# The third group's gate products and sigmoids placed in the prologue of a layer kernel

### What does this kernel compute?

```python
# 1: gated recurrence (scan along the sequence)
forget = sigmoid(x @ W_f.T + b_f);  inp = sigmoid(x @ W_i.T + b_i)
total  = forget + inp + EPS
candidate = x @ W_h.T + b_h
new_info  = (inp / total) * candidate
x1 = x + scan(forget / total, new_info, cond)
# 2: experts
shared = mean_e (silu(x1 @ s_w1[e].T) * (x1 @ s_w3[e].T)) @ s_w2[e].T
s      = sigmoid([x1, cond] @ W_router.T);  top2 of (s + router_bias) -> gates
routed = sum_e (gelu(x1 @ r_w1[e].T) @ r_w2[e].T) * gates[:, e]
x2 = x1 + (shared + routed) / 4
# 3 and 4: a linear layer with a low-rank part per sequence and gelu; a mask
x3 = x2 + gelu(x2 @ (W + low-rank).T + bias);  out = x3 * (1 + mask)
```

### Which lines change?

Group 2's three gate products go into the prologue, behind those of group 1, where 11 of the 14 `keep_clock` products stood. So that both groups' products have banks of their own, group 1 takes `bank[3]`, `bank[4]`, `ACC` and group 2 `bank[0]`, `LINEAR`, `ROUTE`; group 0's router product moves from `ROUTE` to `bank[0]`. Group 2's sigmoids stand behind group 1's, before the first scores, and write to `forget[0]` and `out_sb`; its candidates go to `hidden`. With that the table load for them in step 0 falls away. On DVE `candidates(2)` moves up behind `compare(0)`, and group 0's choice runs through to `gates_out(0)` before `shared(0, 1)`. The load of the x chunk of group 2 moves ahead of the expert weights.

```diff
-        SECOND_GATES = (bank[0], LINEAR, ACC)
+        EARLY_GATES = ((bank[3], bank[4], ACC), (bank[0], LINEAR, ROUTE))
+        FIRST_ROUTE = bank[0]
...
+        def inp_of(g):
+            return out_sb if g == 2 else inp
+
+        def cand_of(g):
+            return hidden if g == 2 else inp_cand
+
+        def route_bank(g):
+            return ROUTE if g else FIRST_ROUTE
...
             sp.dma_start(lin_and_margin[:], wlT).then_inc(consts_loaded, 16)
+            load_x(2)
             sp.dma_start(w_raw[:, W1:W3, :], s1T).then_inc(s1_loaded, 16)
...
-            load_x(2)
             load_lowrank(1)
...
             sigmoids(1)
+            sigmoids(2)
             scores(0)
...
-                if g + 2 < GROUPS:
+                if 1 <= g < GROUPS - 2:
                     load_table("sigmoid_and_others")
                     sigmoids(g + 2)
...
             def first_step():
                 turn_scores(0)
                 compare(0)
+                candidates(2)
                 shared(0, 0)
                 count(0)
-                shared(0, 1)
                 divisors(0)
                 chosen_gates(0)
+                gates_out(0)
+                shared(0, 1)
                 shared(0, 2)
-                gates_out(0)
                 first_x1_low()
                 shared(0, 3)
                 routed_low()
                 normalize(1)
                 suffix_product(1)
-                candidates(2)
                 expert(0, 0)
...
                 if g == 1:
-                    pe.wait_ge((w_eff_ready, w_eff_ready, inp_cand_ready)[n], 1)
-                elif g >= 2 and n == 0:
+                    pe.wait_ge((half_cand, half_forget, inp_cand_ready)[n], 1)
+                elif g == 2:
+                    pe.wait_ge((w_eff_ready, w_eff_ready, route_cond_ready)[n], 1)
...
                 if h == 0 and s == 1:
-                    pe.wait_ge(half_cand, 1)
-                    pe.wait_ge(half_forget, 1)
+                    pe.wait_ge(forget_ready, 2)
+                    pe.wait_ge(inp_ready, 2)
...
             def first_shared(s):
-                pe.wait_ge(*((forget_ready, 2) if s == 2 else (h_shared_ready, 1)))
+                pe.wait_ge(*((score_rows_ready, 1) if s == 2 else (h_shared_ready, 1)))
...
                 pe.wait_ge(x1_ready, g + 1)
                 if g >= 1:
                     pe.wait_ge(score_rows_ready, g)
+                    pe.wait_ge(inp_cand_ready, 3)
+                else:
+                    pe.wait_ge(forget_ready, 3)
...
-                if g + 2 < GROUPS:
+                if 1 <= g < GROUPS - 2:
                     gates_pre(g + 2)
                 shared_down(g, 2)
...
             gates_pre(1)
-            pe.wait_ge(route_cond_ready, 1)
-            keep_clock(2)
-            pe.wait_ge(half_cum, 1)
-            keep_clock(6)
-            pe.wait_ge(half_scaled, 1)
-            keep_clock(6)
+            gates_pre(2)
+            pe.wait_ge(forget_ready, 1)
+            keep_clock(3, bank[1])
             first_shared_half(0, 0)
```

More of the change, by code:

```diff
@@ L140, in build @@
         FIRST_GATES = ((bank[4], bank[0], bank[3]), (bank[1], bank[2], ACC))
-        SECOND_GATES = (bank[0], LINEAR, ACC)
+        EARLY_GATES = ((bank[3], bank[4], ACC), (bank[0], LINEAR, ROUTE))
+        FIRST_ROUTE = bank[0]
         def gate_banks(g):
-            return SECOND_GATES if g == 1 else GATE_BANKS
+            return EARLY_GATES[g - 1] if g < 3 else GATE_BANKS
+        def inp_of(g):
[4 more added lines that the diff above has]
+            return ROUTE if g else FIRST_ROUTE
         UP = (bank[2], bank[3], bank[4], bank[0], bank[1], bank[2], bank[3], bank[4])
@@ L292, in sigmoids @@
                 act.wait_ge(gates_mm, 3 * g + 2)
-                act.wait_ge(inp_cand_ready, g)
-                nc.scalar.activation(inp[:], gate_banks(g)[1][:], ACT.Sigmoid, bias=biases[:, 1:2]).then_inc(inp_ready, 1)
+                if g != 2:
+                    act.wait_ge(inp_cand_ready, g)
+                nc.scalar.activation(inp_of(g)[:], gate_banks(g)[1][:], ACT.Sigmoid, bias=biases[:, 1:2]).then_inc(inp_ready, 1)
             def first_logs(h):
@@ L331, in scores @@
                     act.wait_ge(score_ready, g)
-                nc.scalar.activation(score_rows[:], ROUTE[:, 0:S], ACT.Sigmoid, bias=route_cond[:, g:g + 1])\
+                nc.scalar.activation(score_rows[:], route_bank(g)[:, 0:S], ACT.Sigmoid, bias=route_cond[:, g:g + 1])\
                     .then_inc(score_rows_ready, 1)
@@ L471, in new_infos @@
                     pool.wait_ge(gate_step, GATE_STEPS * (g - 1) + KEPT_STEP)
-                nc.gpsimd.tensor_tensor(new_info[:], inp_cand[:], inv_sum[:], ALU.mult).then_inc(new_info_ready, 1)
+                nc.gpsimd.tensor_tensor(new_info[:], cand_of(g)[:], inv_sum[:], ALU.mult).then_inc(new_info_ready, 1)
             def scale(g):
@@ L498, in gate_total @@
                 pool.wait_ge(x1_ready, g)
-                nc.gpsimd.tensor_tensor(gate_sum[:], forget[g % 2][:], inp[:], ALU.add).then_inc(gate_sum_ready, 1)
+                nc.gpsimd.tensor_tensor(gate_sum[:], forget[g % 2][:], inp_of(g)[:], ALU.add).then_inc(gate_sum_ready, 1)
             def first_low(g):
@@ L607, in candidates @@
                 dve.wait_ge(inp_ready, g + 1)
-                dve.wait_ge(new_info_ready, g)
-                nc.vector.scalar_tensor_tensor(inp_cand[:], gate_banks(g)[2][:], biases[:, 2:3], inp[:], ALU.add, ALU.mult)\
+                if g == 2:
+                    dve.wait_ge(x1_ready, 1)
+                else:
+                    dve.wait_ge(new_info_ready, g)
+                nc.vector.scalar_tensor_tensor(cand_of(g)[:], gate_banks(g)[2][:], biases[:, 2:3], inp_of(g)[:],
+                                               ALU.add, ALU.mult)\
                     .then_inc(inp_cand_ready, 1)
@@ L921, in split_product, with keep_clock @@
                 return nc.tensor.matmul(out, w_hi[:, w, :], lo, start=False, stop=True)
-            def keep_clock(n):
+            def keep_clock(n, out=ROUTE):
                 for _ in range(n):
-                    nc.tensor.matmul(ROUTE[:, 0:128], ones[:], ones[:], start=True, stop=True)
+                    nc.tensor.matmul(out[:, 0:128], ones[:], ones[:], start=True, stop=True)
             def gate_waits(g, n):
                 if g == 1:
-                    pe.wait_ge((w_eff_ready, w_eff_ready, inp_cand_ready)[n], 1)
-                elif g >= 2 and n == 0:
+                    pe.wait_ge((half_cand, half_forget, inp_cand_ready)[n], 1)
+                elif g == 2:
+                    pe.wait_ge((w_eff_ready, w_eff_ready, route_cond_ready)[n], 1)
+                elif n == 0:
                     pe.wait_ge(h_shared_ready, SU * (g - 2) + 2)
-                elif g >= 2 and n == 1:
+                elif n == 1:
                     pe.wait_ge(silu_ready, SU * (g - 2) + 3)
-                elif g >= 2:
+                else:
                     pe.wait_ge(h_shared_ready, SU * (g - 2) + 3)
@@ L964, in lowrank @@
                     pe.wait_ge(h_gated_ready, E * (g - 1) + 4)
+                if g == 1:
+                    pe.wait_ge(inp_ready, 3)
                 if g >= 2:
@@ L1033, in route @@
                     pe.wait_ge(score_rows_ready, g)
+                    pe.wait_ge(inp_cand_ready, 3)
+                else:
+                    pe.wait_ge(forget_ready, 3)
                 for j in range(GB):
-                    last = nc.tensor.matmul(ROUTE[j * TILE:(j + 1) * TILE, 0:S], router[:, 0, :], x1[g % 2][:, j * S:(j + 1) * S],
+                    last = nc.tensor.matmul(route_bank(g)[j * TILE:(j + 1) * TILE, 0:S], router[:, 0, :], x1[g % 2][:, j * S:(j + 1) * S],
                                             start=True, stop=True, tile_position=(0, j * TILE))
@@ L1042, in up @@
                     pe.wait_ge(x1_lo_ready, 1)
-                last_group = g + 2 >= GROUPS
+                no_gates = g == 0 or g + 2 >= GROUPS
                 if e == 0:
@@ L1048, in up @@
                 elif e == 2:
-                    pe.wait_ge(*((h_shared_ready, SU * g + 2) if last_group else (forget_ready, g + 3)))
+                    pe.wait_ge(*((h_shared_ready, SU * g + 2) if no_gates else (forget_ready, g + 3)))
                 elif e == 3:
-                    pe.wait_ge(*((silu_ready, SU * g + 3) if last_group else (inp_ready, g + 3)))
+                    pe.wait_ge(*((silu_ready, SU * g + 3) if no_gates else (inp_ready, g + 3)))
                 elif e == 4:
-                    pe.wait_ge(*((h_shared_ready, SU * g + 3) if last_group else (inp_cand_ready, g + 3)))
+                    pe.wait_ge(*((h_shared_ready, SU * g + 3) if no_gates else (inp_cand_ready, g + 3)))
                 else:
```

### Where does the old version spend its time?

How to read it: one execution, slowest core, us unless ns; L and a number is a source line. 1 busy time by engine, 2 the same in 40 slices (tenths; PEclk the granted TensorE clock), 3 DMA queues, 4 the chain that set the end, 5 groups by cost and what they waited for, 6 DMA issues and landing times.

```text
span 221.0 us, 3044 instructions
## 1 busy us (share of the span) xinstructions
PE 213.1 (96%) x900; PEld 145.3 (66%) x900; DVE 183.2 (83%) x383; ACT 176.0 (80%) x299; POOL 54.3 (25%) x48
## 2 busy tenths in 40 slices
PE   8899999999989899999999999999999999999993
PEld 8676465485756667676766767677767855675762
DVE  3796979998899968988889878989789796993684
ACT  2896998948879688996899788996799747954872
POOL 0002063322450225321260225321260225100100
PEclk9999999999999999999999999999999999999999
DMA  6990064005500256002910256003810157004801
GB/s 193 320 331 9 13 254 156 0 1 191 202 0 0 72 155 246 0 0 89 320 64 0 54 170 248 3 0 89 317 63 3 54 119 299 0 3 124 317 25 70
DMA packets 10128, 25.27 MB, mean 114 GB/s; under 512 B 1408, under 2 KB 3456, under 8 KB 9984
## 3 DMA queue, kind: packets, MB, share of 16 engines
q1 hardware_dynamic: 9680, 24.81, 32.9%
q10 hardware_dynamic: 432, 0.27, 0.4%
HBM read 22.45 MB, written 2.62 MB: 113 GB/s over the span
## 4 chain that ended last, share of the span: by engine, by line
PE 37%; ACT 23%; DVE 15%; issue 9%; DMA 9%; POOL 3%; SPq 2%; DVEq 0%; POOLq 0%; ACTq 0%
ACT L276 7%; ACT gated_hi L369 6%; DMA gates<-gate_dram 5%; PE bank L1028 5%; PE bank L1074 5%; DMA gate_dram<-gate_T 4%; PE bank L925 4%; ACT bank L356 3%; PE bank L919 3%; PE bank L921 3%; PE bank L920 3%; PE bank L973 3%; POOL x_decay L486 3%; DVE scaled_cum L597 2%; DVE h_gated L689 2%
## 5 line engine op out<-in xcount | busy, mean ns | idle before, releaser
L919 PE MATMUL bank<-x_hi,w_hi 128*128 128x512 f32 x105 | 54.8, 522 | 0.0
L276 ACT ACT_TABLE_LOAD x39 | 50.0, 1283 | 1.4 <-PEq L1207 0.7
L689 DVE TENSOR_TENSOR h_gated<-bank,gates 128x512 f32<-128x512 f32 x56 | 37.3, 682 | 6.8 <-DMA gates<-gate_dram 4.2
L920 PE MATMUL bank<-x_hi,w_lo 128*128 128x512 f32 x105 | 41.1, 392 | 0.0
L921 PE MATMUL bank<-x_lo,w_hi 128*128 128x512 f32 x105 | 41.1, 391 | 0.0
L356 ACT ACTIVATE bank<-bank 128x512 f32<-128x512 f32 x56 | 32.4, 581 | 9.5 <-PE bank L921 8.7
L1028 PE MATMUL bank<-h_shared,w_down 128*128 128x512 f32 x64 | 30.0, 593 | 0.2 <-DVE h_shared L679 0.2
L1074 PE MATMUL bank<-h_gated,w_down 128*128 128x512 f32 x58 | 29.5, 595 | 0.4 <-DVE h_gated L689 0.4
L919 PEld LDWEIGHTS bank<-x_hi,w_hi 128*128 128x128 f32 x105 | 19.7, 188 | 12.8 <-issue 9.3
L920 PEld LDWEIGHTS bank<-x_hi,w_lo 128*128 128x128 f32 x105 | 19.8, 188 | 10.4 <-issue 7.7
L679 DVE SCALAR_TENSOR_TENSOR h_shared<-silu,bank 128x512 f32<-128x512 f32 x32 | 21.8, 680 | 4.2 <-ACT silu L345 3.9
(11 more groups left out here) (151 smaller groups left out, 385.1 us busy)
## 6 DMA issues: line engine op xcount, KB each, us to landing
gates<-gate_dram SPq DMA_DIRECT2D x32, 512.0 KB, 5.7
out_T<-out_sb SPq DMA_DIRECT2D x7, 256.0 KB, 2.0
x_all<-in_xT SPq DMA_DIRECT2D x1, 1280.0 KB, 9.8
u_in<-in_uD SPq DMA_DIRECT2D x8, 128.0 KB, 3.1
x_all<-in_xT SPq DMA_DIRECT2D x3, 256.0 KB, 4.1
w_raw<-in_r1T SPq DMA_DIRECT2D x1, 512.0 KB, 6.3
w_down<-in_r2T SPq DMA_DIRECT2D x1, 512.0 KB, 7.9
gate_dram<-gate_T SPq DMA_DIRECT2D x8, 64.0 KB
```

The lines of the kernel that those rows point to most:

```text
L276: nc.scalar.preload_act_table_set(name)
L689: tt(h_gated[k % NH][:], UP[e][:], gates[g % 2][:, e * N:(e + 1) * N], ALU.mult).then_inc(h_gated_ready, 1)
L919: nc.tensor.matmul(out, w_hi[:, w, :], hi, start=True, stop=False)
L920: nc.tensor.matmul(out, w_lo[:, w, :], hi, start=False, stop=False)
```

### What were the times without the change?

| what | before |
|---|---|
| time, median of 3 runs | 222.27 us (221.84 to 222.94) |
| time of the profiled execution | 222.84 us |
| its span | 221.0 us |
| PE busy | 213.1 us (96%) |
| DVE busy | 183.2 us (83%) |
| ACT busy | 176.0 us (80%) |
| ACT table loads | 39, 50.0 us together, 1283 ns each |
| granted TensorE clock, mean | 0.999 |
| chain that ended last | PE 37%, ACT 23%, DVE 15%, issue 9%, DMA 9%, POOL 3% |

### What was predicted before the run?

The prediction took PE to bound the kernel where the change acts; of 2.6 us removed there, 1.7 us was to come through with DVE pacing step 0: 222.3 - 1.7 = 220.6 us, range 219.7 to 222.4.

### What happened to the run time?

The edit hardly moved the run time (-0.35%).

The changed kernel took 221.75 us (median of 15 runs, 220.87 to 222.27) where the kernel before took 222.35 us (median of 15). The ratio is 0.9965, with a 95% interval of 0.9948 to 0.9982: faster by about 0.8 us, a little under half of what was forecast. The ratio is formed over the runs and not from the two medians, which lie 0.6 us apart. The profiled execution took 221.11 us, its span is 219.3 us.

A forecast was written before the change was run, and what follows sets the result against it.

The forecast's parts named there:

- the 1.7 us forecast: Whole kernel: gain expected in step 0 with DVE setting its pace, kept by later steps, 222.3 - 1.7 = 220.6 us.
- PE bounds step 0 before the change: Prologue to group 2's gate products: the chain of waits lies on PE; removing those products takes 2.6 us off it.
- The prologue gets up to 0.3 us shorter: Prologue: added products replace 3.12 us of filler while x1 is awaited; group 1's can start earlier; 0.3 us at most.
- The first routed product starts at 27.4 instead of 29.66 us, 2.2 us gained: PE, step 0: routed weights' split still ends about 27.2 us, so the first routed product starts 2.2 us earlier.
- The rest of the 2.6 us: PE, step 0: not all 2.6 us comes through, since PE, its gates gone, waits for later products from DVE.
- The choice put first delays the products behind the first shared one (`h_shared`) by 1 to 1.5 us: DVE, step 0: the choice before the second shared product makes those behind it 1 to 1.5 us later; PE waits.
- The spread gates should just be there, and the experts' first gated product (`h_gated`) starts near 29.9 instead of 31.63 us, 1.7 us gained: DVE, step 0: candidates and their wait leave, spread gates come about 1 us earlier; first gated expert output gains 1.7 us.
- DVE then sets the pace of step 0, and later steps keep the gain: DVE, not PE, paces step 0, 1.7 us gained; later steps, unchanged and bound by PE, keep it.
- The clock falls while PE idles: First 5 to 8 us of routed products at 1.2 GHz: about 223.8 us; slower by over 0.5% given 9%.

### Why was the prediction half right?

**Main cause of the outcome.** The kernel became 0.8 us faster (ratio 0.9965) because 2.6 us of gate products left PE at a place where PE was the limit. Put back alone in the changed kernel, they return the time to that of before (222.92 us, ratio 0.9998). It was only 0.8 us and not the 1.7 us forecast, because just behind PE stood a second limit: the choice of experts, its store to DRAM, its reload, and DVE. With the gates filled early from the input x, without waiting for the choice (so that the experts are weighted with other numbers), and the choice put back to its old order, the changed kernel reached step 1 1.69 us earlier than before instead of 0.77, and took 220.62 us (ratio 0.9896). The kernel before, with its gates filled early too, took 222.48 us, so that between these two the change, without its new order of the choice, is worth 1.9 us, and 1.72 us at step 1.

Point by point (figures with a plus sign are us from DVE's first transposition of scores; step 1 is reached when DVE starts the fourth group's candidates):

- *PE bounds step 0 before the change.* Right. Filling the gates early in the kernel before left the candidates of step 1 where they were (+35.02 against +34.99 us), and the chain of waits runs along PE without a break from 17.94 to 53.63 us.
- *The prologue gets up to 0.3 us shorter.* No gain can be told. From the first sigmoid to the first transposition of scores it is 12.54 us before, 12.43 us with the change, 12.44 us in the kernel before with only the choice reordered, and 12.84 us in the changed kernel with the old order. DVE's chain to x1 sets that stretch; PE's products only replaced filler in it.
- *The first routed product starts at 27.4 instead of 29.66 us, 2.2 us gained.* The place was right (27.21 us). 29.66 was read from the chain of waits, where a piece begins at the end of the piece before it; in PE's own timeline the same product began at 29.10 us, with a record of 0.79 us against 0.50 us after the change. By its end it came 2.2 us earlier (29.89 and 27.71 us), of which 0.3 us is the whole trace's earlier zero: the change gained 1.9 us there. The rest of the 2.6 us went mostly into PE's waits between the `shared_down` products, as the prediction said it would.
- *The choice put first delays the products behind the first shared one (`h_shared`) by 1 to 1.5 us.* Right for the second, a little under-sized: it came 1.6 us later (+5.12 against +3.48 us). The fourth came only 0.3 us later (+6.88 against +6.60 us). What the forecast missed is who pays. It made the last silu wait 1.11 us, where it waits 0.18 us with the old order. With it the log and exp, the gelu table and DVE's normalisation came later, the last by 0.9 us (+9.19 against +8.33 us).
- *The spread gates should just be there, and the experts' first gated product (`h_gated`) starts near 29.9 instead of 31.63 us, 1.7 us gained.* This is the step that failed. The product started at 30.52 us. The store was issued at 23.68 us, the loads at 26.18, and the quickest took 4.2 us: 30.38 us. Before the change the same sum was 27.39 + 4.1 = 31.5 us, 0.1 us ahead of the product's start at 31.63. So the gates had no slack to spare, and what the loads moved up (0.9 us, +7.72 against +8.63) was all that the product could gain (0.8 us, +12.06 against +12.87). With the gates filled early the product started 0.54 us sooner. The prediction never added issue and landing.
- *DVE then sets the pace of step 0, and later steps keep the gain.* DVE does set the pace, and it lost some of it on the way. The copy of 0.16 us into `carry` took 0.77 us while GpSimd was in a product, and the decay scan behind it started only 0.2 us earlier than before (+14.08 against +14.27). PE, which had more in hand, was still 1.2 us ahead at the small product of `u_in` and `v_in` (+20.83 against +22.03). Then its next product waited 0.34 us for `w_lo` from DVE, and the lead fell to 0.8 us (+21.86 against +22.66), which is what step 1 shows. DVE's two `w_lo` products took 2.11 us there (2.27 us before), starting 0.3 us behind a GpSimd product; in the kernel with PE's products put back, where they came ahead of it, they took 1.28 us. No run takes this wait away alone, so its share of the missing gain is read from the rows and not shown by an experiment. After step 1 nothing changed: 101.99 against 102.00 us over the next four steps.
- *The clock falls while PE idles.* It did not: the mean granted clock was 1.0. The premise failed too. PE was to be idle for about half of 23 to 27 us, and it waited about 0.6 us of them.

The order of the choice was a trade. It brought the loads of the gates 0.9 us forward, and it held back the silu. In the kernel before it gained nothing alone (223.17 us, ratio 1.0010); in the changed kernel, taking it back moved step 1 0.46 us later, and the time (222.11 us) could not be told from the changed kernel's. Once the gates were early, taking it back moved step 1 0.67 us sooner. A version that keeps both, say the second group's candidates behind the choice, was not tried.

### What carries over to other kernels?

When work is taken off the engine that the chain follows, find the second chain before pricing the gain. For each input of the first operation behind the removed work, write down when it is ready, transfers by issue time plus landing time, and take the earliest gain among them, not the work removed. A wait put down to an engine that was done long before is often a transfer, and its arrival can be worked out from the queue's rows. And a start read off the chain of waits is not the start in the timeline: differences should be taken within one view, and by the ends where two records of the same product differ in length.

### What did the hardware show that was not expected?

Three times in these traces an instruction of GpSimd or of DVE that started while the other engine was in one ended only behind it. In the changed kernel:

```profile
28.97 2.18 POOL L484 TENSOR_TENSOR new_info<-inp_cand,gate_sum 128x512 f32<-128x512 f32 x1 [10.69 <-DVE rate L542]
31.29 1.19 POOL L490 TENSOR_TENSOR scaled<-suffix,new_info 128x512 f32<-128x512 f32 x1
...
38.72 1.27 POOL L503 TENSOR_TENSOR x_lo<-x,x_hi 128x512 fp32r<-128x512 f32 x1
...
44.17 1.29 POOL L484 TENSOR_TENSOR new_info<-hidden,gate_sum 128x512 f32<-128x512 f32 x1 [4.19 <-DVE kept L668]
```

The first of these starts 0.13 us after DVE's suffix scan (28.84 to 30.07 us) and takes 2.18 us, where the same product took 1.29 us in step 1. During the second (to 32.48 us) DVE's copy of four columns lasts from 31.73 to 32.50 us instead of 0.16 us. With the gates filled early the order turns: the decay scan starts at 31.25 us, 0.07 us after GpSimd's product, and ends at 33.46 us, which is the product's end, 32.37 us, plus 1.09 us, a little under the scan's own 1.23 us. DVE's gated products, which read one operand from PSUM, ran through GpSimd's product: two of them took 1.26 us beside it with the gates filled early, and 1.29 us at 30.52 us in the changed kernel. The Trainium skill, page "SBUF — State Buffer", section "SBUF: two separate sides", describes the port pair that the two engines share as an exclusive lock, held by whichever started first for its whole instruction; these rows agree, with the three losers ending 1.08, 0.02 and 1.09 us after the winner, a little less than their own 1.29, 0.16 and 1.23 us. It matters here because moving DVE's work forward put it onto GpSimd's product: the copy took 0.6 us longer than alone in the changed kernel, and the scan 1.0 us longer with the gates filled early.
